# A bank of its own for x, and the first layer laid out over the sixteen steps of a tile

## The edit

x gets a PSUM bank of its own (R_BANK). ScalarE's ring goes from three banks to two, and VectorE's ring stays at three. The copy of x waits for the products of the tile before instead of for sum1, and is made a tile earlier; the product of chunk n waits for the matmul of chunk n of the tile before, not for the whole layer. A tile's first-layer work, p_lo, sum1 and the transposes are placed by step numbers (0 to 15): products at steps 0, 2, 8, 10 and 12 (before: all five in the third slot, steps 8 to 11), matmuls at 10, 12, 14 and, in the next tile, 0 and 2 (before: 14, 15 and 0, 1, 2), the halves at 14 (before: 12 and 13), p_lo and sum1 at 4 and 5 (as before).

```diff
-L1_BANK, T_BANK = 0, 1
-A_RING, A_AT = 3, 2
+L1_BANK, T_BANK, R_BANK = 0, 1, 2
+A_RING, A_AT = 2, 3
 D_RING, D_AT = 3, 5
+STEPS = D_TILE * A_BANKS
+L1_AT = {10: 0, 12: 1, 14: 2}
+L1_END = {0: 3, 2: 4}
+P_AT, SUM1_AT = 4, 5
+Z1_AT = {0: 0, 2: 1, 8: 2, 10: 3, 12: 4}
+HALF_AT, R_AT, RELU_AT = 14, 15, 3
+TURN_AT = 7
+SUM2_AT = 8
...
             def place_r(t):
                 act.wait_ge(rep_in[t % 2], 16 * REPS * (t // 2 + 1))
                 if t >= 1:
-                    act.wait_ge(sum1_done, t)
-                if t >= T_BLOCK + 2:
-                    act.wait_ge(s2_taken, block_of(t - 2))
-                nc.scalar.activation(ps[:, L1_BANK, :], x_rep[:, t % 2, 0, :], ACT.Copy).then_inc(r_ready, 1)
+                    act.wait_ge(z1_ready, Z1_OPS * t)
+                nc.scalar.activation(ps[:, R_BANK, :], x_rep[:, t % 2, 0, :], ACT.Copy).then_inc(r_ready, 1)
 
             def half_high(t):
                 act.wait_ge(z1_ready, Z1_OPS * (t + 1))
...
             place_r(0)
             half_high(0)
             relu1(0)
+            place_r(1)
             for g in range(A_LEAD):
                 for c in range(A_BANKS):
                     scale_bank(g, c)
                 if g == 0:
-                    place_r(1)
                     half_high(1)
+            place_r(2)
             for g in range(SLOTS):
                 t, dd = g // D_TILE, g % D_TILE
                 for c in range(A_BANKS):
-                    if dd == 0 and c == 3 and t + 1 < TILES:
-                        relu1(t + 1)
+                    step = A_BANKS * dd + c
                     if g + A_LEAD < SLOTS:
                         scale_bank(g + A_LEAD, c)
-                    if dd == 2 and c == 0:
-                        if t % T_BLOCK == 0 and t:
-                            take_sum2(block_of(t) - 1)
-                        if t + 2 < TILES:
-                            place_r(t + 2)
-                    if dd == 3 and c == 0 and t + 2 < TILES:
+                    if step == RELU_AT and t + 1 < TILES:
+                        relu1(t + 1)
+                    if step == SUM2_AT and t % T_BLOCK == 0 and t:
+                        take_sum2(block_of(t) - 1)
+                    if step == HALF_AT and t + 2 < TILES:
                         half_high(t + 2)
+                    if step == R_AT and t + 3 < TILES:
+                        place_r(t + 3)
             take_sum2(BLOCKS - 1)
 
             act.wait_ge(small_in, 16 * 5)
...
 
                 dve.wait_ge(r_ready, t + 1)
                 dve.wait_ge(rep_in[t % 2], 16 * REPS * (t // 2 + 1))
-                if t >= 1:
+                if t >= 1 and n < SHIFTS:
+                    dve.wait_ge(l1_chunks, SHIFTS * (t - 1) + n + 1)
+                elif t >= 1:
                     dve.wait_ge(l1_done, t)
                 nc.vector.tensor_tensor(z1[:, n, :].rearrange("p (d g r) -> p g d r", d=D_TILE, g=GROUPS),
-                                        by_group(ps[:, L1_BANK, :]), by_group(x_rep[:, t % 2, 1 + n, :]),
+                                        by_group(ps[:, R_BANK, :]), by_group(x_rep[:, t % 2, 1 + n, :]),
                                         ALU.mult).then_inc(z1_ready, 1)
 
             def half_low(t):
...
                         merge(g - 1)
                     if g and q == 3:
                         sum2(g - 1)
-                    if dd == 1 and t + 1 < TILES:
-                        if q == 2:
-                            p_low(t + 1)
-                        if q == 5:
-                            sum1(t + 1)
-                    if t + 2 < TILES:
-                        if dd == 2 and q in (2, 5, 8, 11, 13):
-                            z1_chunk(t + 2, (2, 5, 8, 11, 13).index(q))
-                        if dd == 3 and q == 5:
-                            half_low(t + 2)
-
-                    if q == 10 and block_of(t) + 1 < BLOCKS and (t % T_BLOCK, dd) in ((4, 1), (4, 3), (5, 0), (5, 1)):
-                        turn_x(block_of(t) + 1, ((4, 1), (4, 3), (5, 0), (5, 1)).index((t % T_BLOCK, dd)))
+                    if q % H_BANK != 2:
+                        continue
+                    step = A_BANKS * dd + q // H_BANK
+                    if step == P_AT and t + 1 < TILES:
+                        p_low(t + 1)
+                    if step == SUM1_AT and t + 1 < TILES:
+                        sum1(t + 1)
+                    if step in Z1_AT and t + 2 < TILES:
+                        z1_chunk(t + 2, Z1_AT[step])
+                    if step == HALF_AT and t + 2 < TILES:
+                        half_low(t + 2)
+                    if step == TURN_AT and t % T_BLOCK >= T_BLOCK - TURNS and block_of(t) + 1 < BLOCKS:
+                        turn_x(block_of(t) + 1, t % T_BLOCK - (T_BLOCK - TURNS))
             merge(SLOTS - 1)
             sum2(SLOTS - 1)
 
         @block.tensor
         def _(pe):
-            def l1_full(t, n):
+            def l1(t, n):
                 if n == 0:
                     pe.wait_ge(w0_ready, 1)
-                    pe.wait_ge(z1_ready, Z1_OPS * (t + 1))
-                nc.tensor.matmul(ps[:, L1_BANK, :], w0_in[:, 0, n, :], z1[:, n, :], start=(n == 0), stop=False)
-
-            def l1_half(t):
-                pe.wait_ge(half_lo, t + 1)
-                nc.tensor.matmul(ps[:, L1_BANK, :], w0_lhh[:], half_hl[:], start=False, stop=True).then_inc(l1_done, 1)
+                    if t >= 1:
+                        pe.wait_ge(sum1_done, t)
+                    if t >= T_BLOCK + 2:
+                        pe.wait_ge(s2_taken, block_of(t - 2))
+                if n < SHIFTS:
+                    pe.wait_ge(z1_ready, Z1_OPS * t + n + 1)
+                    nc.tensor.matmul(ps[:, L1_BANK, :], w0_in[:, 0, n, :], z1[:, n, :],
+                                     start=(n == 0), stop=False).then_inc(l1_chunks, 1)
+                else:
+                    pe.wait_ge(half_lo, t + 1)
+                    nc.tensor.matmul(ps[:, L1_BANK, :], w0_lhh[:], half_hl[:], start=False, stop=True).then_inc(l1_done, 1)
 
             def product(g, c, bank):
 
...
                 pe.wait_ge(sum1_done, min(T_BLOCK * (k + 1) + 2, TILES))
                 nc.tensor.transpose(s2_ps, sum2_rows[:, k % 2, :], eye[:]).then_inc(s2_turned, 1)
 
-            for n in range(SHIFTS):
-                l1_full(0, n)
             pe.wait_ge(w0_lo_ready, 1)
-            l1_half(0)
+            for n in range(Z1_OPS):
+                l1(0, n)
             pe.wait_ge(w1_lo_ready, 1)
             for g in range(A_LEAD):
                 for c in range(A_BANKS):
                     for_act(g, c)
-            l1_full(1, 0)
-            l1_full(1, 1)
+            for n in L1_AT.values():
+                l1(1, n)
             for g in range(SLOTS):
                 t, dd = g // D_TILE, g % D_TILE
                 for c in range(A_BANKS):
+                    step = A_BANKS * dd + c
                     if g + A_LEAD < SLOTS:
                         for_act(g + A_LEAD, c)
                     for_dve(g, c)
-
-                    if dd == 0 and t + 1 < TILES:
-                        if c < 2:
-                            l1_full(t + 1, 2 + c)
-                        elif c == 2:
-                            l1_half(t + 1)
-                    if dd == 2 and c == 0 and t % T_BLOCK == 0 and t:
+                    if step in L1_END and t + 1 < TILES:
+                        l1(t + 1, L1_END[step])
+                    if step == SUM2_AT and t % T_BLOCK == 0 and t:
                         turn_sum2(block_of(t) - 1)
-                    if dd == 3 and c >= 2 and t + 2 < TILES:
-                        l1_full(t + 2, c - 2)
+                    if step in L1_AT and t + 2 < TILES:
+                        l1(t + 2, L1_AT[step])
             turn_sum2(BLOCKS - 1)
 
             pe.wait_ge(small_in, 16 * 5)
```

More of the change, by code:

```diff
@@ L128, in build_dlrm @@
         w1_lo_ready = sem("w1_lo_ready")
+        l1_chunks = sem("l1_chunks")
         l1_done = sem("l1_done")
```

## The program it belongs to

```python
e = jnp.stack([tbl_0[ids[:, 0]], ..., tbl_31[ids[:, 31]]], axis=1)   # 1024 x 32 fields x 32
x0 = prev = e
for W in (filter_0, filter_1):                                       # two CIN layers
    z = jnp.einsum('bhd,bmd->bhmd', x0, prev)
    z = z.reshape(b, h * m, d)
    cur = jax.nn.relu(jnp.einsum('bpd,pn->bnd', z, W[0]))            # 128 maps each
    prev = cur; outs.append(cur)
z = jnp.sum(jnp.concatenate(outs, axis=1), axis=-1)
h = jnp.concatenate([z, dense_ctx], axis=1)
h = jnp.maximum(h @ W_top1 + b_top1, 0.0)
h = jnp.maximum(h @ W_top2 + b_top2, 0.0)
y = h @ W_top3
```

## Where the time went without the edit

| | before |
|---|---|
| time, median of 3 (lowest to highest) | 1818.72 us (1817.96 to 1819.2) |
| profiled execution, time / span | 1818.83 / 1817.0 us |
| granted TensorE clock, mean | 0.998 |
| busy: PE, PEld | 1709.8 us (94%), 1270.7 us (70%) |
| busy: DVE, ACT, POOL | 1542.5 us (85%), 1272.1 us (70%), 1393.3 us (77%) |
| chain that ended last | PE 51%, DVE 36%, issue 10% |
| L274, L280 (ACT, one each a tile), mean of one | 619 ns, 630 ns |
| ACT L280 half_hl waits for DVE L389 | 109.7 us in 64 waits |
| ACT L294 waits for PE L499 | 337.1 us in 698 waits |
| DVE L428 waits for PE L499 | 169.9 us in 281 waits |
| PEld L497 waits for DVE ps L428 | 59.5 us in 64 waits |

### Profiler output for the unedited kernel

How to read it: one execution, slowest core, us unless ns; L and a number is a source line. 1 busy time by engine, 2 the same in 40 slices (tenths; PEclk the granted TensorE clock), 3 DMA queues, 4 the chain that set the end, 5 groups by cost and what they waited for, 6 DMA issues and landing times.

```text
span 1817.0 us, 27208 instructions
## 1 busy us (share of the span) xinstructions
PE 1709.8 (94%) x6808; PEld 1270.7 (70%) x6808; DVE 1542.5 (85%) x5159; ACT 1272.1 (70%) x4315; POOL 1393.3 (77%) x1044
## 2 busy tenths in 40 slices
PE   0599999999999999999999999999999999999998
PEld 0277677777777777777777777777777777777773
DVE  0498998899889889889988998998998899889881
ACT  1377677777777777777777777777677777777772
POOL 6289888788788878878887877888788776666670
PEclk9999999999999999999999999999999999999999
DMA  4422212221221222122122212212221221221000
GB/s 109 155 59 65 80 53 66 79 75 44 78 78 53 67 79 72 48 78 78 47 73 79 72 47 79 78 46 74 80 64 55 79 76 39 76 76 59 15 1 0
DMA packets 84368, 119.45 MB, mean 66 GB/s; under 512 B 13201, under 2 KB 34321, under 8 KB 84082
## 3 DMA queue, kind: packets, MB, share of 16 engines
q1 hardware_dynamic: 75586, 112.73, 19.3%
q0 software_dynamic: 8192, 4.21, 1.6%
q10 hardware_dynamic: 432, 0.79, 0.1%
HBM read 109.29 MB, written 8.39 MB: 65 GB/s over the span
## 4 chain that ended last, share of the span: by engine, by line
PE 51%; DVE 36%; issue 10%; POOL 2%; ACT 1%; DMA 1%; DVEq 0%; ACTq 0%; SPq 0%
DVE acc L428 24%; PE ps L497 13%; PE ps L487 12%; PE ps L499 12%; PE ps L498 12%; DVE z L389 6%; DVE ps L428 2%; POOL emb L212 2%; DVE sum_wide L412 2%; DVE sum_rows L447 1%; DVE ps L434 1%; PE ps L491 1%; PE ps L565 1%; ACT scaled L294 1%; PE ps L559 0%
## 5 line engine op out<-in xcount | busy, mean ns | idle before, releaser
L294 ACT ACTIVATE scaled<-ps,emb 128x128 f32<-128x128 f32 x4096 | 1163.1, 372 | 339.1 <-PE ps L499 337.1
L428 DVE SCALAR_TENSOR_TENSOR acc<-ps,emb,acc 128x128 f32<-128x128 f32 x3328 | 964.5, 346 | 144.2 <-PE ps L499 141.8
L497 PE MATMUL ps<-w_lo,p_hi 128*128 128x512 f32 x2048 | 913.3, 446 | 40.7 <-DVE ps L428 32.1
L219 POOL TENSOR_TENSOR scaled<-scaled 128x1024 f32<-128x1024 f32 x256 | 615.2, 2403 | 291.5 <-ACT scaled L294 289.6
L499 PE MATMUL ps<-w_hi,p_lo 128*128 128x512 f32 x2048 | 802.7, 392 | 0.0
L498 PE MATMUL ps<-w_hi,p_hi 128*128 128x512 f32 x2048 | 801.0, 391 | 0.0
L497 PEld LDWEIGHTS ps<-w_lo,p_hi 128*128 128x128 f32 x2048 | 384.8, 188 | 218.4 <-DVE ps L428 59.5
L498 PEld LDWEIGHTS ps<-w_hi,p_hi 128*128 128x128 f32 x2048 | 385.1, 188 | 128.4 <-issue 60.1
L499 PEld LDWEIGHTS ps<-w_hi,p_lo 128*128 128x128 f32 x2048 | 384.3, 188 | 83.6
L222 POOL TENSOR_TENSOR scaled<-scaled 128x512 f32<-128x512 f32 x256 | 331.9, 1296 | 20.1
L487 PE MATMUL ps<-z,w_in 128*128 128x512 f32 x512 | 264.7, 601 | 60.8 <-DVE z L389 60.8
(11 more groups left out here) (42 smaller groups left out, 284.6 us busy)
## 6 DMA issues: line engine op xcount, KB each, us to landing
x_rep<-x_by_field SPq DMA_DIRECT2D x381, 256.0 KB
x_by_field<-x_t SPq DMA_DIRECT2D x128, 64.0 KB
emb<-table,ids_sb POOLq DMA_INDIRECT x256, 2.4
scaled<-filt SPq DMA_DIRECT2D x1, 2048.0 KB, 11.1
t_w<-w_top SPq DMA_DIRECT2D x2, 512.0 KB
x_rep<-x_by_field ACTq DMA_DIRECT2D x3, 256.0 KB
w_in<-filt SPq DMA_DIRECT2D x1, 384.0 KB, 3.7
w_in<-filt_t SPq DMA_DIRECT2D x1, 384.0 KB, 3.8
```

Of the source, the lines that this page charges most:

```text
L219: nc.gpsimd.tensor_tensor(scaled[:, s, 0:8, :], scaled[:, s, 0:8, :], scaled[:, s, 8:16, :], ALU.add).then_inc(halved, 1)
L294: one = nc.scalar.activation(scaled[:, g % 3, H_BANK * c + j, :], ps[:, A_AT + n % A_RING, j * N2:(j + 1) * N2], ACT.Copy, scale=field_sca ...
L428: nc.vector.scalar_tensor_tensor(to, ps[:, D_AT + n % D_RING, j * N2:(j + 1) * N2], field_scalar(g, H_BANK * (A_BANKS + c) + j), before, A ...
L497: nc.tensor.matmul(to, p_hi[:, t % 2, cols], w1_lo[:, c, :], start=True, stop=False)
```

## On the chip

Faster: a run takes 3.1% less time than it did.

The kernel after takes 1762.76 us (median of 4 runs, 1761.08 to 1763.15) against 1818.34 us (1817.25 to 1819.2) on the same chip: a ratio of 0.9693, 95% interval 0.9676 to 0.971, or 55.6 us less. The spans of the two profiled executions differ by as much: 1817.0 to 1761.3 us. The granted clock is 0.998 in both.

A forecast was written before the change was run, and what follows sets the result against it. The prediction took TensorE to set the loop's pace, except for one wait a tile for VectorE's bank; removing 0.77 us in about 62 tiles gives 48 us, so 1818.7 - 48 = 1771 us, range 1760 to 1792.

The forecast's parts named there:

- 0.77 us a tile: Loop, once a tile: TensorE waits for a bank VectorE frees late; 0.66 + 0.11 us lost, about 48 us over 62 tiles.
- VectorE's backlog after the change: VectorE's work within a tile: with products moved apart, its backlog stays near 1 us, which the ring of three covers.
- the price of ScalarE's ring of two: ScalarE's banks: one large operation leaves it some 0.4 us late; two banks still cover about 0.6 us.
- The way to the slower side: ScalarE's ring: TensorE waits 0.4 us three times a tile, giving 1846 us; slower by over 0.2% had chance 0.07.
- the sentence that an earlier copy of x changes little for TensorE: Copy of x: making it earlier, with less waiting at the half's copy, changes little, since ScalarE waits anyway; no size given.

## Afterwards

### Why the prediction was right

Predicted were 1771 us within 1760 to 1792; measured were 1762.8. The main cause of the 55.6 us is that VectorE no longer falls further behind within a tile than its three banks can hold, so TensorE's wait once a tile, 0.7 us or more, is gone: the time between VectorE's release of a bank and TensorE's next matmul into it, at its smallest in a plain tile, went from 0.06 to 0.81 us. With x's own bank and the rings of two and three kept, but the products, the first-layer matmuls and the halves at their old places, the kernel took 1818.1 us, as long as before. With only the products put back it took 1767.4, with only the matmuls 1759.5: each of the two spreadings alone keeps the backlog inside the ring. With one bank moved from VectorE's ring to ScalarE's it took 1826.2 us, and TensorE's weight loads waited 194 times for VectorE.

- The forecast lost 0.77 us a tile before, read off one tile, and 62 times that made 48 us. The reading was good: with the first-layer matmuls where they were before, but the products spread, a plain tile took 25.62 us against 26.4, 0.8 less. The loop gained 49.1 us in 61 tiles, 0.81 each. That it came so close has some luck in it, for 0.81 is a mean of two kinds which the forecast didn't part: 0.7 us in plain tiles (the new places of the matmuls cost 0.07 of the 0.8), 1.2 us in the 14 tiles where VectorE also made two transposes of x (26.9 to 25.69 us).
- The forecast put VectorE's backlog after the change near 1 us and had three banks cover it. In plain tiles VectorE now finishes a bank at most 2.43 us behind TensorE, 1.17 us where it keeps up, so the backlog peaks near 1.3 us (1.8 with a transpose; the ends of matmuls are modelled). Three banks cover it; with two, the same places cost 1.0 us a tile.
- The forecast put the price of ScalarE's ring of two at nothing, and it is close to that. TensorE's waits for ScalarE's banks are 4.1 us of weight loads and 1.3 us of matmuls in the whole trace. The way to the slower side, 0.4 us three times a tile, did not come about: from the third block on ScalarE is done with a bank 0.56 us or more before TensorE needs it.
- The step that failed is the sentence that an earlier copy of x changes little for TensorE; beside it, the sum had no term for the start. In the loop nothing speaks against the sentence, for before, too, ScalarE was done with a bank 1.3 us or more before TensorE needed it. It fails at the start, where the ring can't hide a wait: matmuls that begin with the first product, and x of the second tile copied ahead of ScalarE's first banks, brought the loop forward. With these two alone put back the kernel took 1769.0 us, 6.2 us more than after. They are most of the 8 us between forecast and measurement.

What the bank of its own is for: it gives the layout room. With x left in the first layer's bank and the products spread as far as that allows, the wait for the ring went, but the first matmul then waited for the last product, 26.9 us in all, and the kernel took 1799.7 us. Whether a later place for that matmul would do without the bank wasn't tried.

The Trainium skill, "Perfetto Trace Analysis", section "Optimization Strategy", says that a gap repeating on the engine that should be saturated can mean that there isn't enough SBUF or PSUM for the next tile. The trace agrees as far as the gap was a wait for a bank; but VectorE kept its three banks in the change, and the gap went when its work was placed evenly.

The Trainium skill, "Perfetto Trace Analysis", section "Optimizing Scalar/DVE Operations", says that breaking up instructions may help where a VectorE that isn't saturated causes bubbles on other engines. Here VectorE was 85% busy and caused them, and laying whole products out between its other work was enough; no run here broke one up.

### What to carry to other kernels

An engine that has slack over a tile can still stall another: add up its work step by step against the pace of the engine that it serves, and compare the peak of the backlog with what its ring of buffers holds, not the averages. Spreading the lump on either side, the consumer's extra work or the producer's pauses, keeps the peak down. Give the banks to the ring whose consumer's work comes in lumps: here one bank moved away from it cost 63 us. Price the start and the end by themselves: an order that a ring hides in the loop can cost whole waits before the ring is full.

### What the runs showed of the hardware that had not been expected

Matmuls of the second layer start 0.227 us apart where no first-layer matmul is near, and 0.230 to 0.231 us apart in the stretch between them, in before and after alike, with the mean granted clock at 0.998. With the first-layer matmuls at steps 10, 12, 14, 0 and 2 this stretch is longer than with them at 14, 15, 0, 1 and 2: the mean start-to-start distance of neighbouring second-layer matmuls in the loop (those under 0.28 us) is 0.2289 us in after and 0.2280 us in the kernel with only these matmuls put back. For the 96 of a tile that is about 0.09 us, near the 0.07 us a tile by which that kernel is the faster one (25.62 against 25.69 us; 1759.5 against 1762.8 us in all). What causes it wasn't tried.

Two neighbouring tiles of the first block take 27 to 29 us in all of these kernels (28.2 and 28.2 in before, 27.9 and 28.3 in after). This change doesn't reach them. In after VectorE waits for GpSimd's fold 11 times, 10.8 us in all, and all 11 lie between 104 and 190 us, in and around these tiles; but the list of before has no such wait, and no run here tried the cause.
